# Attention outputs of a graph-attention layer: TensorE transposes exchanged for VectorE 32x32 turns, on-chip transfers and GpSimd sums

**Profiler page.** How to read it: one execution, slowest core, us unless ns; L and a number is a source line. 1 busy time by engine, 2 the same in 40 slices (tenths; PEclk the granted TensorE clock), 3 DMA queues, 4 the chain that set the end, 5 groups by cost and what they waited for, 6 DMA issues and landing times.

```text
span 2959.3 us, 58948 instructions
## 1 busy us (share of the span) xinstructions
PE 2888.1 (98%) x16400; PEld 2505.3 (85%) x16400; DVE 2546.2 (86%) x5490; ACT 2225.9 (75%) x4113; POOL 1909.1 (65%) x1127
## 2 busy tenths in 40 slices
PE   5899999999999999999999999999999999999996
PEld 4788888888888888888888888888888888888885
DVE  6888888888888888888888888888888888888883
ACT  4777777777777787778777778777777777777772
POOL 1566666776666676666676667666667666666763
PEclk8999999999999999999999999999999999999998
DMA  5565655665656666556666556656566656566652
GB/s 164 136 150 143 161 145 151 153 164 142 154 148 155 152 159 153 147 146 157 158 147 160 146 145 163 156 143 164 142 153 154 163 143 157 147 150 153 152 145 64
DMA packets 374716, 442.68 MB, mean 150 GB/s; under 512 B 44176, under 2 KB 306320, under 8 KB 374672
## 3 DMA queue, kind: packets, MB, share of 16 engines
q1 hardware_dynamic: 374672, 442.15, 59.5%
HBM read 72.88 MB, written 33.55 MB: 36 GB/s over the span
## 4 chain that ended last, share of the span: by engine, by line
PE 92%; DVE 2%; issue 1%; DMA 1%; SPq 1%; ACT 1%; POOL 1%; DVEq 0%; ACTq 0%; POOLq 0%
PE group_bank L415 57%; PE score_bank L471 15%; PE o_bank L495 15%; PE o_bank L505 2%; PE group_bank L459 2%; SPq L361 1%; DVE blocks L768 1%; DVE score_bank L758 1%; DMA PTLO<-blocks 0%; DMA KS<-KS 0%; POOL PTLO L986 0%; SPq L352 0%; DVE KS L735 0%; PE o_bank L415 0%; DVE stats L811 0%
## 5 line engine op out<-in xcount | busy, mean ns | idle before, releaser
L986 POOL TENSOR_TENSOR PTLO<-PTLO,PTHI 128x1024 fp32r<-128x1024 f32 x512 | 1232.4, 2407 | 764.7 <-ACT PTHI L605 763.9
L598 ACT ACTIVATE score_bank<-score_bank,nmin 128x512 f32<-128x512 f32 x1024 | 678.5, 663 | 421.5 <-DVE nmin L758 409.3
L758 DVE CUSTOM_DVE_ANT_0 score_bank<-score_bank,mask 128x512 f32<-128x512 f32 x1024 | 711.1, 695 | 239.3 <-PE score_bank L471 225.7
L768 DVE STREAM_TRANSPOSE blocks<-score_bank 128x512 f32<-128x512 f32 x1024 | 728.3, 711 | 63.5 <-ACT score_bank L598 58.3
L471 PE MATMUL score_bank<-KS,QS 128*128 128x512 f32 x2048 | 658.1, 403 | 29.8 <-DVE blocks L768 16.0
L605 ACT CAST PTHI<-PTLO 128x1024 fp32r<-128x1024 f32 x512 | 537.0, 1049 | 16.5 <-DMA PTLO<-blocks 9.6
L495 PE MATMUL o_bank<-PTHI,VS 128*128 128x256 f32 x2048 | 540.4, 286 | 6.5 <-POOL PTLO L986 6.4
L495 PE MATMUL o_bank<-PTLO,VS 128*128 128x256 f32 x2048 | 531.6, 281 | 0.0
L495 PEld LDWEIGHTS o_bank<-PTHI,VS 128*128 128x128 f32 x2048 | 388.0, 189 | 42.7 <-POOL PTLO L986 6.3
L495 PEld LDWEIGHTS o_bank<-PTLO,VS 128*128 128x128 f32 x2048 | 386.9, 189 | 31.8
L415 PE MATMUL group_bank<-AT,H 128*128 128x512 f32 x1524 | 400.7, 399 | 13.1 <-POOL H L980 13.0
(11 more groups left out here) (73 smaller groups left out, 3430.4 us busy)
## 6 DMA issues: line engine op xcount, KB each, us to landing
PTLO<-blocks SPq DMA_DIRECT2D x2048, 128.0 KB, 2.7
KS<-KS SPq DMA_DIRECT2D x256, 256.0 KB, 4.1
hn<-in_x_dram SPq DMA_DIRECT2D x128, 256.0 KB, 3.9
acc<-in_x_dram SPq DMA_DIRECT2D x128, 256.0 KB, 2.8
out_dram<-res SPq DMA_DIRECT2D x128, 256.0 KB, 2.6
blocks<-in_L_gnn_Wk_dram SPq DMA_DIRECT2D x1, 1024.0 KB, 8.2
res<-in_L_gnn_Wq_dram SPq DMA_DIRECT2D x1, 1024.0 KB, 10.8
acc<-in_adj_dram SPq DMA_DIRECT2D x1, 1024.0 KB, 10.6
```

The lines of the kernel that those rows point to most:

```text
L598: nc.scalar.activation(scores[:], scores[:], ACT.Exp, scale=-1.0, bias=nmin[:, h, i:i + 1], accum_out=sums[:, h, i:i + 1]).then_inc(exp_do ...
L758: nc.vector.tensor_tensor_reduce(scores[:], scores[:], mask[:, i], 1.0, 3.4e38, ALU.add, ALU.min, nmin[:, h, i:i + 1]).then_inc(masked, 1)
L768: nc.vector.transpose(to[:, :, :, i % 2], score_bank[score_place(m)][:].rearrange("p (j c b) -> p b j c", j=TB, b=4)).then_inc(turned, 1)
L986: nc.gpsimd.tensor_tensor(PTLO[:, k % 4], PTLO[:, k % 4].bitcast(F32), PTHI[:, k % 2].rearrange("p m q r -> p q m r").bitcast(F32), ALU.su ...
```

**Starting point.**

| what | before |
|---|---|
| time, median of 3 runs | 2964.53 us (2964.19 to 2964.74) |
| the profiled execution's own time, and its span | 2961.07 us, 2959.3 us |
| TensorE busy; its granted clock | 2888.1 us (98%); 0.99 |
| VectorE busy | 2546.2 us (86%) |
| ScalarE busy | 2225.9 us (75%) |
| GpSimd busy | 1909.1 us (65%) |
| 512 transposes of outputs on TensorE (L505), median of one | 271 ns, its weight load 140 ns |
| VectorE turning of one 128 x 512 tile (L768), mean | 711 ns |
| VectorE sum of the two halves (L776), 256 of them, median | 683 ns |
| ScalarE copy of the lower half (L617), 256 of them, median | 583 ns |
| GpSimd low part (L986), 512 of them, mean | 2407 ns |
| all on-chip and off-chip transfers | 442.15 MB, 59.5% of 16 engines' span |

**Computes.**

```python
BATCH, TOK, DIM, HEADS, HD = 32, 512, 512, 8, 64
# layer 0
h = relu(layernorm(x))
q, k, v = h @ Wq + bq, h @ Wk + bk, h @ Wv + bv            # split into 8 heads of 64
scores = einsum('bihd,bjhd->bhij', q, k) / 8 + where(adj == 0, -1e9, 0)
x = x + einsum('bhij,bjhd->bihd', softmax(scores), v)      # heads side by side
# layer 1
h = relu(layernorm(x))
x = x + norm_adj @ (h @ weight) + bias                     # norm_adj from adj and its degrees
```

**Modification.** The lower-half copy, the sum on VectorE and the four transposes of each pair on TensorE go, and with them the division on VectorE. Instead, for each head, VectorE turns the whole `o_bank` tile (128 x 512) in 32 x 32 squares into `stage`; SyncE issues four transfers that put each group of 32 partitions of `stage` into its place in `landed`; GpSimd adds the high and low halves (128 x 256), multiplies by the inverted softmax sums and adds the result to `acc`. An `o_bank` buffer is free once VectorE has turned it. The last head of a batch is made and added in step 37, that is in step 5 of the next batch, ahead of the low part of that step. The second layer norm's steps, the additions of `bv` and the loads of `acc` are moved later by up to two steps.

```diff
@@ -48,19 +48,19 @@
 
 PARTS = (3, 2, 3, 3, 2, 3, 2, 3) * 4
 
-X1_STATS = (5, 5, 6, 6)
-X1_RSTD = 7
-X1_APPLY = (8, 8, 10, 11)
-X1_HI = (9, 9, 11, 12)
-X1_LO = (10, 10, 12, 14)
+X1_STATS = (6, 6, 7, 7)
+X1_RSTD = 8
+X1_APPLY = (9, 9, 10, 11)
+X1_HI = (10, 10, 11, 12)
+X1_LO = (11, 12, 12, 14)
 X_STATS = (26, 27, 28, 29)
 X_RSTD = 30
 X_APPLY = (0, 1, 2, 3)
 X_LOAD = (22, 22, 23, 23)
 X_FIRST = dict(load=(0, 0, 1, 1), stats=(3, 3, 4, 4), rstd=5, apply=(6, 6, 7, 7))
 ADD_BIAS = (6, 6, 8, 10)
-ADD_BV = (15, 18, 20, 22)
-ACC_LOAD = (11, 11, 13, 14)
+ADD_BV = (16, 19, 22, 24)
+ACC_LOAD = (12, 13, 13, 15)
 K_DOUBLE = {6: (2, 0), 15: (3, 0), 25: (0, 1), 31: (1, 1)}
 STORE = {2: 0, 4: 1, 7: 2, 9: 3}
 LAST_STORE = {25: 0, 27: 1, 29: 2, 31: 3}
@@ -152,29 +152,13 @@
...
-DIRECT = (3,)
-DIVIDED = PAIRS - len(DIRECT)
...
-JOIN_LAG = (2, 2, 2, 2)
...
+MAKE_AT = (10, 14, 18, 22, 26, 30, 34, 37)
+ADD_AT = (16, 18, 20, 24, 28, 30, 34, 37)
+
+
+def heads_at(table, b, n, first):
+
+    return [(b - m // GB, h) for h, m in enumerate(table) if m % GB == n and not (first and m >= GB)]
...
@@ -238,7 +222,9 @@
         blocks = sb("blocks", [P, 2, 2 * DIM])
         PTLO = sb("PTLO", [P, 4, 4, 2 * TB, 32], F32R)
         PTHI = sb("PTHI", [P, 2, 2 * TB, 4, 32], F32R)
-        osum = sb("osum", [P, 2, TB, P])
+        stage = sb("stage", [P, 4, TB, 32])
+        landed = sb("landed", [P, 4, TB, 32])
+        att = sb("att", [P, 2, 2, TB, 32])
         acc = sb("acc", [P, TB, DIM])
...
@@ -362,6 +338,15 @@
                                  blocks[32 * q:32 * q + 32, k % 2].rearrange("c (b e) -> c b e", b=4)
                                  ).then_inc(exchanged[k % 4], 16)
 
+            def exchange_out(b, h):
+
+                sp.wait_ge(o_turned, HEADS * b + h + 1)
+                sp.sem_inc(sp_gate, 1)
+                need(sp, o_summed, HEADS * b + h)
+                for q in range(4):
+                    sp.dma_start(landed[:, q].rearrange("p i r -> p (i r)"),
+                                 stage[32 * q:32 * q + 32].rearrange("c b i r -> c b (i r)")).then_inc(o_landed, 16)
+
...
@@ -370,6 +355,9 @@
                 for n in range(HEADS * TB):
                     if n % 2 == 0 and not (last and n // 2 + 1 >= HALVES):
                         exchange(b, n // 2 + 1)
+                    done_head = ours(b, head_after(n, 0), HEADS, first)
+                    if done_head:
+                        exchange_out(*done_head)
                     for t in range(TB):
                         if first and X_FIRST["load"][t] == n:
...
@@ -478,10 +467,7 @@
                 h, half = k // 2, k % 2
                 if blocks_of_j[0] == 0 and half == 0:
 
-                    if h % 2 == 0:
-                        need(pe, o_done, HEADS * b + h - 1)
-                    else:
-                        pair_left(pe, b, h // 2 - 1)
+                    need(pe, o_turned, HEADS * b + h - 1)
                     if h % 4 == 0:
                         pe.wait_ge(done["V"], 4 * b + 2 * (h // 4) + 2)
                 if blocks_of_j[0] == 0:
@@ -498,13 +484,6 @@
                 if blocks_of_j[-1] == TB - 1:
                     mm.then_inc(pv_done, 1)
 
-            def turn_out(b, p):
-
-                pe.wait_ge(o_done, HEADS * b + 2 * p + 2)
-                for i in range(TB):
-                    mm = nc.tensor.transpose(o_bank[1][:, P * i:P * i + P], osum[:, p % 2, i], ident[:])
-                mm.then_inc(o_turned, 1)
...
@@ -605,17 +580,6 @@
                 nc.scalar.copy(PTHI[:, k % 2].rearrange("p m q r -> p q m r"),
                                PTLO[:, k % 4].bitcast(F32)).then_inc(pt_hi, 1)
 
-            def o_lower_half(b, h):
-
-                act.wait_ge(pv_done, HALVES * b + 2 * (h + 1))
-                bb, p = (b, h // 2 - 2) if h > 3 else (b - 1, PAIRS - 2 + h // 2)
-                if p in DIRECT:
-                    need(act, o_turned, PAIRS * bb + p + 1)
-                else:
-                    need(act, att_added, DIVIDED * bb + divided(p) + 1)
-                rows = slice(HD * (h % 2), HD * (h % 2) + HD)
-                nc.scalar.copy(osum[rows, h // 2 % 2].rearrange("p i n -> p (i n)"), o_bank[h % 2][HD:P, :]).then_inc(o_lower, 1)
-
...
@@ -768,44 +726,16 @@
                 nc.vector.transpose(to[:, :, :, i % 2], score_bank[score_place(m)][:].rearrange(
                     "p (j c b) -> p b j c", j=TB, b=4)).then_inc(turned, 1)
 
-            def o_add(b, h):
-
-                dve.wait_ge(o_lower, HEADS * b + h + 1)
-                rows = slice(HD * (h % 2), HD * (h % 2) + HD)
-                both = osum[rows, h // 2 % 2].rearrange("p i n -> p (i n)")
-                nc.vector.tensor_tensor(both, o_bank[h % 2][0:HD, :], both, ALU.add).then_inc(o_done, 1)
+            def turn_out(b, h):
+
+                dve.wait_ge(pv_done, HALVES * b + 2 * (h + 1))
+                nc.vector.sem_inc(dve_gate, 1)
+                need(dve, o_landed, 64 * (HEADS * b + h))
+                nc.vector.transpose(stage[:], o_bank[h % 2][:].rearrange("p (i c b) -> p b i c", i=TB, b=4)).then_inc(o_turned, 1)
 
             def invert_sums(b, p):
                 dve.wait_ge(exp_done, 2 * TB * (PAIRS * b + p + 1))
                 nc.vector.reciprocal(sums[:, 2 * p:2 * p + 2], sums[:, 2 * p:2 * p + 2]).then_inc(rsums_done, 1)
-
-            def normalise_out(b, p):
-                dve.wait_ge(rsums_done, PAIRS * b + p + 1)
-                dve.wait_ge(o_turned, PAIRS * b + p + 1)
-                nc.vector.tensor_tensor(
-                    osum[:, p % 2].rearrange("p i (h d) -> p i h d", d=HD),
-                    o_bank[1][:].rearrange("p (i h d) -> p i h d", i=TB, d=HD),
-                    sums[:, 2 * p:2 * p + 2].rearrange("p h i -> p i h").unsqueeze(3).to_broadcast([P, TB, 2, HD]),
-                    ALU.mult).then_inc(att_done, 1)
-
-            def add_pair(b, p):
-                dve.wait_ge(rsums_done, PAIRS * b + p + 1)
-                dve.wait_ge(o_turned, PAIRS * b + p + 1)
-                dve.wait_ge(acc_biased, PAIRS * b + p + 1)
-                for i in range(TB):
-                    for e in range(2):
-                        cols = slice(P * p + HD * e, P * p + HD * e + HD)
-                        last = nc.vector.scalar_tensor_tensor(
-                            acc[:, i, cols], o_bank[1][:, P * i + HD * e:P * i + HD * e + HD],
-                            sums[:, 2 * p + e, i:i + 1], acc[:, i, cols], ALU.mult, ALU.add)
-                last.then_inc(pair_added, 1)
-
-            def join(b, p):
-                invert_sums(b, p)
-                if p in DIRECT:
-                    add_pair(b, p)
-                else:
-                    normalise_out(b, p)
 
             def ln_stats(n, b, src, t):
                 nc.vector.bn_stats(ln[n]["stats"][:, t], src[:, t]).then_inc(stats_done[n], 1)
@@ -841,10 +771,9 @@
                             group_lo(*part, b)
                         done_head = ours(b, head_after(n, 0), HEADS, first)
                         if done_head:
-                            o_add(*done_head)
-                        done_pair = joined(b, n, first)
-                        if done_pair:
-                            join(*done_pair)
+                            turn_out(*done_head)
+                        if n % HEADS == 5:
+                            invert_sums(b, n // HEADS)
                         if not first:
...
@@ -859,8 +788,7 @@
                 for t in range(TB):
                     if X1_STATS[t] == n:
                         if t == 0:
-                            dve.wait_ge(att_added, DIVIDED * (b + 1))
-                            dve.wait_ge(pair_added, len(DIRECT) * (b + 1))
+                            dve.wait_ge(att_added, HEADS * (b + 1))
                         ln_stats(1, b, acc, t)
                         if t == TB - 1:
...
@@ -960,17 +886,27 @@
                                         bv_rows[:, cols].unsqueeze(1).to_broadcast([P, TB, P]),
                                         ALU.add).then_inc(acc_biased, 1)
 
-            def add_attention(b, p):
-                pool.wait_ge(att_done, DIVIDED * b + divided(p) + 1)
-                pool.wait_ge(acc_biased, PAIRS * b + p + 1)
-                cols = slice(P * p, P * p + P)
-                nc.gpsimd.tensor_tensor(acc[:, :, cols], acc[:, :, cols], osum[:, p % 2], ALU.add).then_inc(att_added, 1)
+            def make_attention(b, h):
+
+                pool.wait_ge(o_landed, 64 * (HEADS * b + h + 1))
+                need(pool, att_added, HEADS * b + h - 1)
+                nc.gpsimd.tensor_tensor(att[:, h % 2], landed[:, 0:2], landed[:, 2:4], ALU.add).then_inc(o_summed, 1)
+                pool.wait_ge(rsums_done, PAIRS * b + h // 2 + 1)
+                pool.wait_ge(o_summed, HEADS * b + h + 1)
+                nc.gpsimd.tensor_tensor(att[:, h % 2], att[:, h % 2],
+                                        sums[:, h].unsqueeze(1).unsqueeze(3).to_broadcast([P, 2, TB, 32]),
```

(70 more changed lines are left out.)

**Estimate beforehand.** TensorE was taken to bound the kernel, with 92% of the chain. From 2964.5 us, 56 saved and 7 added (3 lost overlap, 4 program end) gave 2915.5; with scattered waits 2917 us, between 2900 and 2952.

**Effect.** The kernel now needs 3.2% more time.

| | before | after |
|---|---|---|
| time, median | 2964.36 us (4 runs, 2961.88 to 2964.74) | 3057.95 us (4 runs, 3055.95 to 3064.15) |
| ratio | | 1.0321, 95% interval 1.0303 to 1.0339 |
| TensorE busy, span | 2888.1 us of 2959.3 us | 2871.3 us of 3054.5 us |
| TensorE idle (span less busy) | 71 us | 183 us |
| granted clock, mean | 0.990 | 0.982 |

The account below looks back on a forecast made before the run.

Parts of the forecast that it names:

- The saving: TensorE, 128 pairs: dropping four transposes takes the gap before the next scores from 0.56 to 0.12 us, 56 us in all.
- VectorE's and GpSimd's loads: Per batch: VectorE about 4 us less; GpSimd 11.6 us more on 60.4, making 72 of some 89 us, which fits.
- The end of the program: Program end, where the new output path has nothing to hide behind: 4 us added.
- a share of 0.75: Transfer engines: exchange bytes grow by a quarter, share goes from 0.62 to about 0.75, with a small rise in landing time.
- the condition that nothing else would begin to hold TensorE up: Whole kernel: what leaves TensorE, 92% of the chain, shortens the kernel as long as nothing else holds it up.
- 3 us of lost overlap: Over all batches, for the last head's path: 3 us added to the time.
- The tight place: Last head of a batch: turning, issue, landing and GpSimd operations make 7.9 us; VectorE waits for them 8.5 us after turning.
- The strongest way to the other side: VectorE's blocked wait or GpSimd's late low parts stall TensorE 3.5 us in 31 batches, about 3020 us; slower had chance 0.10.

**Why the prediction was wrong.**

The prediction was 2917 us with a range of 2900 to 2952, and a chance of 0.10 for slower. The measured 3058 us is slower by 3.2%.

**The main cause is the issue time of the new transfers in SyncE's ordered list.** Each head's output needs four transfers, and SyncE takes about 2.5 us to issue them, 20 us in each batch of some 95 us. SyncE already issued the squares of the weights, the key copies, and the loads and stores. It now runs late: its waits for the turned squares fell from 1008 to 196 us in total, and TensorE's waits behind it (for low parts, for the second layer's operand `H` and for key copies) grew by 117 us. Without these transfers, but with all the new work of VectorE and GpSimd, the kernel took 2904.4 us; with SyncE's waits for the turned outputs kept and nothing issued, 2909.3 us; with the issues added, of transfers as large but that nobody waited for, 3023.7 us; the full change, where GpSimd and VectorE wait for the landing too, 3058 us. So 114 of the 149 us above the kernel that waits only come with the issues, and 34 us with the waits for the landing on top. All but the last of these times are of one run each; the steps of 114 and 34 us are far above the 3 to 8 us by which the runs of the kernels before and after differ among themselves.

**The saving was right.** I took 0.44 us for the four transposes of a pair, 56 us in all. TensorE's busy time without the transfers was 57.7 us below the kernel before, and that kernel was 60 us faster than the median of 2964.4.

**VectorE's and GpSimd's loads were right enough.** I forecast 4 us less of VectorE's time in a batch, 128 us in all. Its busy time fell by 120 us without the transfers, but only by 58 us with them; most of the difference is one small instruction that slowed beside GpSimd (25.3 us in all without the transfers, 72.9 with them). GpSimd's operations of 128x256 took 0.74, 0.61 and 0.74 us, where I had 0.65 for each; busy, it came to 74 us in a stretch of 94, where I said 72 of 89. None of it costs time by itself (2904.4 us with all of it). With the transfers in place it does: with GpSimd's three operations cut to 4 elements per partition the kernel took 3035.8 us, 22 less than 3058. The end of the program, where I allowed 4 us, grew by 3: from the start of the last matmul of a weighing to the end it is 47.4 us in place of 44.3.

**The transfers were counted in the wrong unit.** I asked what they add to the transfer engines, found a share of 0.75 and called that harmless. The share was too high for the bytes, which grew by 15% (442 to 509 MB) and would have taken 0.62 to 0.71; measured it was 0.69 in one stretch and 0.664 in the whole. But harmless it was: with the same four transfers cut to 4 rows each the kernel took 3052.8 us, only 5 less. What I left out is the time of the engine that issues them. I used 2.5 us of issue for the one path of a batch's last head, and never asked what the same 2.5 us of the other seven heads would delay in SyncE's list. The sum by itself would not have told me: 8 x 2.5 us in 32 batches are 640 us, and SyncE's waits before came to 1142.

**The step that failed** is the condition that nothing else would begin to hold TensorE up. I checked it for VectorE, GpSimd and the transfer engines and not for SyncE, and its price in my sum was 3 us of lost overlap. Against the kernel without the transfers the change took 154 us more, and in the profiled span, which grew by 152, 111 are idle time of TensorE and 41 busy time.

The Trainium skill, in DMA: Bandwidth & Descriptors, section Issuing engines are not separate DMA queues, says that starting DMAs from several engines saves only the time of the sequencer, "which is usually small relative to the DMA itself". Here it isn't small: each of the four took 0.6 us to issue, 2.5 us for the four, and one landed 2.1 us after its issue. The other half of the sentence, that a second issuer saves sequencer time, fits the run in which ScalarE issued them: SyncE's waits for the squares went back to 1122 us. But that kernel took 3119 us, as the exponentials then stood behind the issues on ScalarE; 298 us of ScalarE's idle time ahead of them is put down to that, and ScalarE's issuing makes 10% of that kernel's chain.

**The tight place was another one.** I named VectorE's wait for the last head of a batch, and low parts handed over late by GpSimd. The first hardly occurred: VectorE waited for the last head 7.3 us in the whole run, in 2 batches of 32. The strongest way to the other side that I gave, 3020 us from a stall of 3.5 us in each of 31 batches, has the low parts in it but not their reason. Its 108 us of stalls are close to the 112 us by which TensorE's idle time grew, but that is luck, as the path was another; and it left out the 41 us below. The biggest single stall starts with the load of the fourth `acc` row, issued behind the transfers of a turned output: in one batch it started 3.2 us after GpSimd had freed the row, GpSimd idled 4.65 us for it, and TensorE 1.93 us for the next low part. With the `acc` loads placed ahead of those transfers, and nothing else changed, the kernel took 3003.9 us, 54 less, GpSimd's wait for `acc` fell from 148 to 17 us, and TensorE's for the low parts from 78 to 15. The other 99 us above 2904.4 stayed. 79 of them are more idle time of TensorE, which its waits put mainly to the second layer's operand `H` (52 us) and to key copies (22 us). The key copies stand behind SyncE's issues; by what path `H` comes late wasn't tried.

**With the stalls TensorE's own work took longer.** TensorE's idle time rose by 112 us, from 71 to 183. Its busy time should have been 2830 us, as without the transfers, and was 2871: 41 us more, for the same instructions. A part fits a lower clock after stalls. After one stall of 1.93 us the granted clock was 0.50 for 3 us, where it had been 1.00, and a pair of score matmuls took 1.00 us in place of 0.62. In the mean the clock was 0.982 in place of 0.990, and 0.8% of 2830 us is an estimated 23 us. The rest isn't explained: with the `acc` loads placed ahead, the busy time was 2853.2 us, 23 us more than without the transfers, at a mean clock of 0.988. The two parts, 112 + 41 - 58 saved, make the 95 us by which the profiled span grew.

**What to carry to other kernels.**

When a change swaps work of the busiest engine for transfers, count the issuing engine as an engine: number of transfers times issue time, added to what its list already holds, and look at what stands behind them in order. The sum is not enough, though. SyncE's four longest waits before came to 1142 us, the new issues need 32 x 20 = 640, and the kernel still lost 114 us by them, as slots of 2.5 us stood ahead of transfers that an engine was waiting for, like the load of `acc`. So go through the list step by step. A small load whose place in the list is free should go ahead of a group that waits (54 us here), and a busy compute engine is no free issuer.

**What the runs showed of the hardware that I had not expected.**

Between the on-chip tiles, issue time hardly depends on size: four transfers of 64 KB took 2.48 us to issue, four of 128 KB 2.51 us, and four of 2 KB 2.58 us, all in the median. One load of 256 KB from off-chip memory into `acc` took only 0.38 us.

A tiny VectorE instruction can take far longer beside a GpSimd one, and end with it. The variance of the layer norm, 128x4 with both inputs on chip, took 163 ns in the median before, when GpSimd stood idle waiting for it, and 993 ns after, up to 1978. From the timelines of VectorE and of GpSimd after:

```profile
1553.65 1.83 DVE L750 SCALAR_TENSOR_TENSOR var<-mv 128x4 f32<-128x4 f32 x1
```

```profile
1553.08 2.39 POOL L922 TENSOR_TENSOR PTLO<-PTLO,PTHI 128x1024 fp32r<-128x1024 f32 x1
```

It ended at 1555.48, GpSimd's subtraction at 1555.47. The Trainium skill says in SBUF — State Buffer, section Who interferes with whom, that a VectorE instruction with two SBUF inputs contends with a GpSimd instruction that reads SBUF; this trace agrees, with 1.83 us for one of 0.16. The 64 of them took 72.9 us in place of 11.9, 61 us more of VectorE's time in the whole run. In the kernel without the transfers the mean was 0.40 us, against 1.14. With the `acc` loads placed ahead the 64 took 75.1 us, and that kernel was 54 us faster, so this isn't what made the time; whether it adds to it wasn't tried.
